# Node numbers read from PSUM, mixed sums in other banks, and ScalarE's tile work ahead of a copy, in a four-layer graph network

## The diff under test

The node numbers are copied to PSUM bank 7 at the head of each of the first three layers, and the select reads them there. The mixed sum, which had bank 7, goes to bank 6 in the first and third layers and to bank 4 in the second. In the second layer the mixed sum of the third quarter waits for ScalarE's copy of the pair turned in bank 4. In the fourth layer ScalarE's work on finished tiles (scaling, normalizing and the square root) comes after the exponentials and ahead of the copy of turned probabilities and of the masks, where it came after them.

```diff
-        cross_sum = ps[:, 7, 0:D]
+        node_no = ps[:, 7, 0:P]
+        cross_sum = [ps[:, bank, 0:D] for bank in (6, 4, 6)]
...
                     if not last or k + 1 < RG:
                         exponentials(g + 1, (k + 1) % 2)
-                    if not last or k + 1 < RG:
-                        copy_probs(g + 1, (k + 1) % 2)
-                    if not last or k + 3 < RG:
-                        mask_logits(g + 3)
                     if k == 1 and inside:
                         if not isinstance(i, int) or i > JOB_LAG:
                             normalize_out(i - JOB_LAG - 1)
                         scale(i - JOB_LAG)
                     if k == 3 and inside:
                         root_4(i - JOB_LAG)
+                    if not last or k + 1 < RG:
+                        copy_probs(g + 1, (k + 1) % 2)
+                    if not last or k + 3 < RG:
+                        mask_logits(g + 3)
...
-                    nc.tensor.matmul(cross_sum, sel_x[:, :], ring[:, (2 + k) % RG * G, 0:D], start=True,
+                    if layer == 1 and k == 2 and r >= 1:
+                        pe.wait_ge(sem["xT_sbuf"], XS[1] + r)
+                    nc.tensor.matmul(cross_sum[layer], sel_x[:, :], ring[:, (2 + k) % RG * G, 0:D], start=True,
                                      stop=True).then_inc(sem["summed"], 1)
...
-                v.tensor_tensor(into, iota[:, :].rearrange("p (o e) -> p o e", o=1).to_broadcast([P, G, P]),
+                v.tensor_tensor(into, node_no.rearrange("p (o e) -> p o e", o=1).to_broadcast([P, G, P]),
                                 m[:, bass.ds(g * G, G), 1:2].to_broadcast([P, G, P]), ALU.is_equal).then_inc(sem[done], 1)
...
-                    v.tensor_tensor(dst, cross_sum, dst, ALU.add).then_inc(sem["added"], 1)
+                    v.tensor_tensor(dst, cross_sum[layer], dst, ALU.add).then_inc(sem["added"], 1)
...
             def aggregate_all(layer, during):
+                link(v.tensor_copy(node_no, iota[:, :]))
                 select(layer, -1, 2)
```

## The computation

```python
def layer_0(x):  h = x @ W.T + b;          return segment_sum(h[dst], src)
def layer_1(h):  z = (1 + eps) * h + segment_sum(h[src], dst)
                 r = relu(z @ W1 + b1) @ W2 + b2 + h
                 return relu(layernorm(r) * gamma + beta)
def layer_2(x):  h = (1 + eps) * x + segment_sum(edge_weight[:, None] * x[dst], src)
                 h = bn_relu(h @ W1 + b1); return bn_relu(h @ W2 + b2)
def layer_3(x):  h = lrelu(x @ w_W + w_b); edge_h = lrelu(edge_attr @ ew_W + ew_b)
                 e = concat([h[src], h[dst], edge_h]) @ a_W + a_b
                 alpha = segment_softmax(e, src)
                 return lrelu(segment_sum(alpha * h[dst], src))
for layer in (layer_0, layer_1, layer_2, layer_3):
    x = layernorm(x + layer(x))
```

## Baseline

| | |
|---|---|
| time, median of 3 | 6909.65 us (6900.83 to 6927.67) |
| profiled execution | 6906.28 us, span 6904.5 us |
| busy share PE, DVE, ACT, POOL | 53%, 52%, 20%, 57% |
| mean granted TensorE clock | 0.728 |
| first selects of layers 1, 2 and 3 | 1641.8, 2799.0 and 4036.1 us |
| last select of layer 3 | 5175.8 us |
| gathers (L633) of layers 1 and 3 | 1568, mean 988 ns |
| gathers (L633) of layers 2 and 4 | 1616, mean 969 ns |
| selects (L1708) | 98 in each of three layers, medians 1225, 1225, 1216 ns |

### Profiler output for the unedited kernel

The page is one execution under the profiler, slowest core; times in us unless marked ns, Lnnn a source line. Parts: engine busy times, 40 slices in busy tenths (PEclk is TensorE's granted clock), DMA queues, the critical chain, the costliest instruction groups (busy, mean ns, idle before and its releaser), DMA issues. The chain is left out here.

```text
span 6904.5 us, 70285 instructions
## 1 busy us (share of the span) xinstructions
PE 3682.2 (53%) x13440; PEld 2677.5 (39%) x13440; DVE 3576.2 (52%) x11602; ACT 1410.7 (20%) x4446; POOL 3919.9 (57%) x4035
## 2 busy tenths in 40 slices
PE   5545455533555555455555645555555565555555
PEld 4423334422333333334433424344343444444444
DVE  8463544355444444455555544444444655655555
ACT  1000000000000000000000012222224255555555
POOL 1646556634667666566666646666660355555553
PEclk8777777765676777677777767667777777777777
DMA  3111111112333333233333323333320222222223
GB/s 100 43 31 41 37 38 43 43 27 60 97 96 97 96 97 96 83 93 92 92 90 93 91 67 92 91 93 90 90 85 14 87 82 81 81 79 84 80 80 62
DMA packets 257374, 520.92 MB, mean 75 GB/s; under 512 B 88217, under 2 KB 128621, under 8 KB 257139
## 3 DMA queue, kind: packets, MB, share of 16 engines
q0 software_dynamic: 179984, 423.92, 21.8%
q1 hardware_dynamic: 77155, 94.66, 4.7%
HBM read 483.72 MB, written 34.57 MB: 75 GB/s over the span
## 5 line engine op out<-in xcount | busy, mean ns | idle before, releaser
L633 POOL DMA_INDIRECT ZT<-table,meta_dst x1616 | 1566.4, 969 | 1297.4 <-PE ps L1164 451.8
L1154 PE MATMUL ps<-ZT,xT 128*128 128x256 f32 x4704 | 1599.8, 496 | 1067.4 <-DVE ACC L1745 703.8
L633 POOL DMA_INDIRECT ZT<-table,meta_src x1568 | 1548.6, 988 | 814.3 <-issue 377.9
L1154 PEld LDWEIGHTS ps<-ZT,xT 128*128 128x128 f32 x4704 | 1122.1, 250 | 1539.6 <-issue 700.8
L1745 DVE TENSOR_TENSOR ACC<-ps,ACC 128x256 f32 x2352 | 998.0, 424 | 1225.2 <-issue 467.1
L594 POOL DMA_INDIRECT rec_src<-ZT x800 | 770.9, 964 | 683.8 <-DVE ZT L1667 445.9
L1164 PE MATMUL ps<-ZT,xT 128*128 128x256 f32 x1664 | 603.5, 540 | 552.4 <-ACT xT L906 339.3
L1164 PEld LDWEIGHTS ps<-ZT,xT 128*128 128x128 f32 x1664 | 460.3, 284 | 679.1 <-DVE X L2051 500.0
L1661 DVE SCALAR_TENSOR_TENSOR meta_src<-ps,bc 128x256 f32<-128x256 f32 x800 | 291.6, 421 | 620.6 <-remote 397.5
L1116 PE MATMUL ps<-ewW,xT 128*128 128x256 f32 x1600 | 588.9, 470 | 0.0
L1115 PE MATMUL ps<-bias,ones 128*128 128x256 bf16 x800 | 260.6, 326 | 584.5 <-DVE ZT L1667 280.5
(11 more groups left out here) (412 smaller groups left out, 4330.4 us busy)
## 6 DMA issues: line engine op xcount, KB each, us to landing
ACC<-in_edge_attr SPq DMA_DIRECT2D x200, 240.0 KB
ZT<-table,meta_dst POOLq DMA_INDIRECT x1616
ZT<-table,meta_src POOLq DMA_INDIRECT x1568
rec_src<-ZT POOLq DMA_INDIRECT x800
table<-X SPq DMA_DIRECT2D x98, 128.0 KB
table<-ZT SPq DMA_DIRECT2D x49, 128.5 KB
table<-z SPq DMA_DIRECT2D x12, 512.0 KB
out<-X SPq DMA_DIRECT2D x48, 128.0 KB
```

The source lines that it names most:

```text
L633: pool.indirect_dma_start(ring[:, s % R, 0:width], None, table[layer], bass.IndirectOffsetOnAxis(ap=ids[:, s, 0:1].bitcast(I32), axis=0)). ...
L1154: nc.tensor.matmul(slot_sum(j), sel[:, k % 2, j, :], ring[:, (2 + k) % RG * G + j, 0:D], start=True, stop=True).then_inc(sem["summed"], 1)
```

## A guess before measuring

It took GpSimd's select-stretched gathers to bound the first layer (about 90% occupied) and VectorE to come late in the second. Sum: -22 -12 -8 +30 -15 = -27 us, so 6883 us, within 6815 to 6950.

## Measured

Run time went up by 3.0%.

The changed kernel takes 7129.21 us (median; 7108.38 to 7138.45) against 6917.13 us for the kernel before in the same runs: a ratio of 1.0302, 95% interval 1.0288 to 1.0317. It is 212 us slower. The second layer holds nearly all of it, as the first and last starts of the select show.

A forecast was written before the change was run, and what follows sets the result against it.

The forecast's parts named there:

- VectorE comes late anyway: Second layer, third quarter: VectorE reaches the mixed sum late, so its later start costs 1.3 us for each of 23 rounds.
- 7.4 us later: Second layer, third quarter: how much later the mixed sum would start, waiting for ScalarE's copy of the turned tile.
- 1.3 us a round: Second layer: the cost taken for the mixed sum's delay in each of 23 rounds, 30 us.
- the round read: Second-layer round before the change: mixed sum ran at 3314.67, VectorE added it at 3320.72, ScalarE's copy ended at 3322.08.
- strongest way to the other side: Second layer: VectorE's chain holds the rounds, third-quarter delay passes on, 4 us a round, 92 us, 6945 us; slower 0.15.
- the stretch: First three layers: a gather meeting the select took 1.63 us, 0.68 us more than a free one; expected to go.
- the 42 us credited for it: Gains from gathers no longer stretched: 22 us in the first layer, 12 in the third, 8 in the second.
- 34 less: First and third layers: the gain credited to gathers no longer stretched, 22 and 12 us.
- about 90% occupied: First layer: GpSimd's occupancy as the prediction took it, the ground for crediting 22 us there.
- credited with 15 us: Fourth layer: gain from moving ScalarE's tile work, 15 us of 1400, though it looks like 2 us a round.
- the work fits there: Fourth layer: tile work fits ScalarE's wait ahead of the copy, 427.8 us in 1000; 15 us credited.

## Looking back

### Why the prediction was wrong

**The main cause.** The forecast was 27 us faster; the kernel became 212 us slower, 3.0% (2.9 to 3.2%). The main cause is the wait that the mixed sum of the second layer's third quarter got with its new place in bank 4: TensorE may not start it before ScalarE has copied the turned pair out of that bank. Put alone into the kernel before, the wait cost 2.2% (2.0 to 2.4%), 148 us, about 6.4 us in each of 23 rounds. With the wait kept in the changed kernel, but ScalarE's copy of the turned pair moved ahead of the normalization of the pair before it, the time fell from 7129 to 6946 us, and 0.6% (0.4 to 0.8%) of loss was left. With only the wait and the moved copy in the kernel before, none was left (6913 against 6917 us; ratio 0.9990, 0.9971 to 1.0010). So neither bank 4 nor the wait as such makes this loss, but what stood in front of the copy in ScalarE's program: a normalization that needs VectorE's scales, which are computed only after the second quarter's sums. The wait tied TensorE's third quarter to the end of VectorE's second.

**The step that failed: "VectorE comes late anyway".** The prediction saw the wait and its length. It said that the mixed sum would start 7.4 us later; in the changed kernel TensorE waited for the copy 201 us in 23 rounds, 8.7 us a round. It then let only 1.3 us a round, 30 us in all, reach the time, since VectorE came late to that sum in the round read. That counted the first instruction that VectorE would wait for and not those behind it, and the first alone was worth more: VectorE waited for the mixed sum 64 us in 22 rounds, 2.9 us each, where it had waited 7 us in the whole layer before. The mixed sum is followed by eight sums of its quarter, the pair's dense product and eight sums of the next quarter on the same engine, all behind the same wait. In one round of the changed kernel VectorE waited 2.88 us for the mixed sum, then 1.28, 0.72 and 0.49 us for pairs of the third quarter and 2.55 and 3.24 us for the first two of the fourth; in the round read before the change, the pairs of the third quarter came with gaps of some 0.2 us. Over the layer its adds of pairs waited 169 us for TensorE instead of 58, and GpSimd waited 409 us for ring slots instead of 148. TensorE had been working ahead of VectorE (in the round read it ran the mixed sum 6 us before VectorE added it), and that lead was the slack: the wait took it away. The layer went from 1237 to 1427 us, 8.2 us a round. The prediction had this mechanism as its strongest way to the other side, but at 4 us a round and 6945 us, half the size; its own 7.4 us passed on in full would have made 170 us in 23 rounds.

**The gathers: the stretch went, the gain did not come.** A gather that met the select was longer, and with node numbers in PSUM the means fell from 988 to 947 ns and from 969 to 951 ns, as forecast. The Trainium skill, "GPSIMD Engine Reference", section "1. Specifications", says that GpSimd shares its SBUF interfaces with VectorE, with contention when a VectorE instruction has two SBUF inputs; these means agree. But the 42 us credited for it did not show. With the PSUM select in the first and third layers alone, where no wait was added, the kernel took 0.18% (0.02 to 0.35%) more, 12 us, not 34 less. The prediction took GpSimd as about 90% occupied in the first layer; the rows before have 785.4 us busy and 186.6 us between gathers in 1159 us, 84%, and the rest is waits, 73.5 us of them for TensorE to free a ring slot. That wait rose to 99.5 us with the PSUM select in the first and third layers alone, and to 124.3 us in the changed kernel: GpSimd did not set the pace, and a gather that ended sooner met the full ring sooner.

**The fourth layer: credited with 15 us, worth nothing.** The reordered tile work alone gave 1.0012 (0.9996 to 1.0028). Before, copies of turned probabilities started 14.1 us apart both where tile work lay between them and where none did; after, they start 14.1 us apart too. By the program the copy waits for TensorE alone; in one period before the change a copy ended at 5803.56, TensorE's sums began at 5803.71, its turns at 5809.23, and the next copy at 5816.64, with ScalarE idle for 7.49 us ahead of it. The tile work lay in such idle time. The prediction read this rightly ("the work fits there") and should have credited zero.

**What stays open.** By subtraction the select from PSUM, with the banks that go with it, takes something of its own. The changed kernel with only the select put back to SBUF took 2.4% (2.0 to 2.8%) more than the kernel before instead of 3.0% (2.9 to 3.2%); with the copy ahead, 0.6% (0.4 to 0.8%) remained in the changed kernel and nothing in the kernel before. That makes some 35 to 55 us, although the select itself is no longer (median 1224 ns from PSUM, 1225 from SBUF in the first two layers). No row shows how, and the profiles, one of each kernel, do not settle where. Ahead of the first select the eight kernels profiled do the same work but for the copy of the node numbers, and still took from 1639.6 to 1672.3 us. The changed kernel with the copy ahead took 17.7 us more there than the kernel before with the wait and the copy ahead, of 31.5 us between these two profiles. The first layer took 1167.7 to 1176.6 us in the three kernels that select from PSUM in it and 1153.8 to 1167.8 us in the five that select from SBUF, which points to the select. The second layer, where no late copy held it, took 1217.7 us with the select from PSUM and 1216.8 to 1237.1 us with the select from SBUF, which does not. A second layer that selects from PSUM without the wait has no time: a kernel with its mixed sum in the other half of the bank that the select reads was written, but nothing in it orders TensorE's write against VectorE's read, and it gave no result. The Trainium skill, "PSUM — Partial Sum Buffer", section "PSUM bank collisions raise a hardware error", says that two engines on one bank at once, in the same partitions, raise an error even on different columns; no run here shows it.

### What to carry to other kernels

Before a resource is shared at the price of a wait, follow the releaser back through its own engine's program: what stands in front of it there can be what the wait costs, and moving the releaser forward may make the wait free (here 7059 us with the wait alone, 6913 us with the releaser moved forward as well, 6917 us with neither). Count the delay for everything behind the waiting instruction on its engine, not only for the first consumer: a producer that loses its lead takes the slack from the whole round. And a highly occupied engine sets the pace only if it does not itself wait for another to let it go on: read what ends its idle time before crediting it with a gain.

### What the runs showed of the hardware

TensorE's granted clock was low where it had stood idle: in the stretch from 3510 to 3520 us of the changed kernel, in which it was busy for 1.09 us, the clock stood at 0.50, the lower of its levels (1.2 of 2.4 GHz). The columns of the row are the stretch and its length, busy time (and instructions) of PE, PEld, DVE, ACT and POOL, granted clock, DMA share, GB/s.

```profile
3510.00:3520.00 10.00, 1.09 (x4) 0.69 (x4) 6.28 (x13) 2.19 (x4) 0.00 (x0) 0.50 0.05 17
3520.00:3528.00 8.00, 7.93 (x24) 6.53 (x25) 3.39 (x8) 0.00 (x0) 4.40 (x5) 0.64 0.27 77
3528.00:3536.00 8.00, 7.45 (x36) 6.04 (x34) 2.64 (x5) 0.84 (x2) 6.00 (x7) 1.00 0.37 108
```

The sums released by the wait thus began at the lower level, and the mean over the second layer fell from 0.72 to 0.67. But the same quarter began at the lower level before the change too:

```profile
3313.00:3315.00 2.00, 1.45 (x5) 1.08 (x6) 1.77 (x4) 0.00 (x0) 0.00 (x0) 0.50 0.17 53
3315.00:3322.00 7.00, 6.22 (x18) 4.39 (x17) 5.44 (x14) 2.12 (x4) 3.91 (x4) 0.69 0.15 45
```

Its mixed sum took 1.19 us and its eight sums 5.54 us before, 1.19 and 5.96 us in the changed kernel; in the changed kernel with the copy ahead, which is 184 us faster, one round also has 0.50 and then 0.64. TensorE's busy time over the layer was 674.2 us before and 669.8 us in the changed kernel. The ends of matmuls are modelled, and no run separates the two, but these rows point to the late start and not to the clock.
